# An expert mask broadcast through a DRAM scratch in place of selector products and copies

### What does this kernel compute?

```python
def _L0_ffn_ref(x, Wr, W1s, b1s, W2s, b2s, W1p, b1p, W2p, b2p):
    B, S, D, F, E, K = (8, 512, 64, 256, 8, 2)
    shared = gelu(x @ W1s + b1s) @ W2s + b2s
    rw = jax.nn.softmax(x @ Wr, axis=-1)
    topw, topi = jax.lax.top_k(rw, K)
    topw = topw / jnp.sum(topw, axis=-1, keepdims=True)
    mask = jnp.sum(jax.nn.one_hot(topi, E, dtype=topw.dtype) * topw[..., None], axis=-2)
    h = gelu(jnp.einsum('bsd,edf->bsef', x, W1p) + b1p)
    priv = jnp.einsum('bsef,efd->bsed', h, W2p) + b2p
    routed = jnp.einsum('bsed,bse->bsd', priv, mask)
    return shared + routed
h = _L0_tok_ref(x, ...)
h = h + _L0_attn_ref(_layernorm(h), ...)
h = h + _L0_ffn_ref(_layernorm(h), ...)
```

### Which lines change?

`maskT` holds the eight rows of the mask in 32 bits. A transfer writes it to a DRAM scratch of 8 x 512; eight transfers read it back, each one row of 512 repeated on 64 partitions, two for a pair. The selector products, their constants and copies, and the split of the mask go. The scheduler's lengths, priorities and parameters are other ones, so the order on every engine changes; it also sees the transfers as steps of their own.

```diff
 STAGE = [
...
-    ("dve", 4, 3.45, ["pool3"]), ("pool", 4, 1.0, ["dve4"]), ("pool", 8, 1.5, ["pool4"]), ("dve", 5, 1.2, ["pool4"]), ("act", 9, 1.3, ["pool8"]),
...
+    ("dve", 4, 4.84, ["pool3"]), ("pool", 4, 1.02, ["dve4"]), ("pool", 8, 1.62, ["pool4"]), ("dve", 5, 1.3, ["pool4"]), ("act", 9, 1.43, ["pool8"]),
...
-         ("route", 0, "T", "dve", 0), ("route", 3, "U", "dve", 3)] + [("spread", j, f"S{j % 2}", "dve", j) for j in range(PAIRS)]
+         ("route", 0, "T", "dve", 0), ("route", 3, "U", "dve", 3)]
...
-URGENT = {
...
-          ("up", "act", 0): -5.3, ("up", "pe", 0): 10.3}
+URGENT = {("conv", "pool", 0): 2.1, ("down", "act", 0): 27.4, ("down", "pe", 0): -1.5, ("fold", "dve", 0): -1.7,
...
+          ("sum", "dve", 0): 114.7, ("sum", "pool", 0): -3.2, ("up", "act", 0): 397.5, ("up", "pe", 0): -1.5}
 YOUNGER = 0
-RANKED = 3.381
+RANKED = 1.746
 FILL = 0.6
-HOP = 0.15
+HOP = 0.05
+TAIL = {"pe": 0.16, "dve": 0.08, "act": 0.11, "pool": 0.0, "sp": 0.0}
+BEGIN = {"pe": 5.0, "act": 10.0, "dve": 10.7, "pool": 8.5, "sp": 10.0}
 FILLER = 0.22
 SWITCH = 1.3
+TILED = 0.1
+FORMS = {"down": 1, ("stage", 7): 2, "spread": 3, ("route", 3): 4}
...
-        add("route", g, "dve", 2, 1.25, ("route", "act", 1), ("route", g - 1, "pe", 3))
+        add("route", g, "dve", 2, 0.9, ("route", "act", 1), ("route", g - 1, "pe", 3))
         add("route", g, "pe", 3, 0.25, ("route", "dve", 2))
-        add("route", g, "dve", 3, 0.4, ("route", "pe", 3), ("spread", g - 1, "pe", PAIRS - 1))
+        add("route", g, "dve", 3, 0.45, ("route", "pe", 3), ("spread", g - 1, "sp", 0))
+        add("spread", g, "sp", 0, 2.2, ("route", "dve", 3), ("spread", g - 1, "sp", PAIRS))
         for j in range(PAIRS):
-            add("spread", g, "pe", j, 0.25, ("route", "dve", 3), ("sum", g - 1, "dve", j),
-                *([("spread", "pe", j - 1)] if j else []))
-            add("spread", g, "dve", j, 0.6, ("spread", "pe", j))
+            add("spread", g, "sp", j + 1, 3.0, ("spread", "sp", j), ("sum", g - 1, "dve", j))
...
-            add("sum", g, "dve", j, 0.8, ("down", "pe", 2 * j + 2), ("spread", "dve", j), pair("pool", j - 2), pair("dve", j - 1))
+            add("sum", g, "dve", j, 0.8, ("down", "pe", 2 * j + 2), ("spread", "sp", j + 1), pair("pool", j - 2), pair("dve", j - 1))
...
-    ("ident", P), ("hmask", HEADS), ("vmask", 2 * C), ("pri", BUCKETS), ("iota", E), ("sel", PAIRS * P),
+    ("ident", P), ("hmask", HEADS), ("vmask", 2 * C), ("pri", BUCKETS), ("iota", E),
...
-        ms = sb("ms", [P, GB, 2, E], F16)
-        maskT = sb("maskT", [16, TOK], F16)
+        maskT = sb("maskT", [E, TOK])
...
+            def spread(g):
+
+                sp.wait_ge(s["maskT"], g + 1)
+                for j in range(PAIRS if g > 0 else 0):
+                    sp.wait_ge(s[f"mbc{j}"], 32 * g)
+                sp.dma_start(mask_d, maskT[:, :]).then_inc(s["mask_out"], 16)
+                sp.wait_ge(s["mask_out"], 16 * (g + 1))
+                for j in range(PAIRS):
+                    if g > 0:
+                        sp.wait_ge(s["z"], PAIRS * (g - 1) + j + 1)
+                    for half in range(2):
+                        row = bass.AP(mask_d.tensor, (2 * j + half) * TOK, [[0, C], [1, TOK]])
+                        sp.dma_start(mbc[C * half:C * half + C, j, :], row).then_inc(s[f"mbc{j}"], 16)
+
+            def store(g):
+
                 sp.wait_ge(s["ot"], g + 1)
                 sp.dma_start(out[GB * g:GB * g + GB].rearrange("b t c -> t b c"), ot(g)[:, :, :]).then_inc(stored[g], 16)
+
+            spread(0)
+            for g in range(1, GROUPS):
+                spread(g)
+                store(g - 1)
+            store(GROUPS - 1)
...
-                    act.activation(sel16[:, :, :].rearrange("p j k -> p (j k)"), sec("sel", PAIRS * P, 16), ACT.Copy).then_inc(
-                        s["consts16"], 1)
...
-                    mchain.link(dve.tensor_tensor(mask[:, :, :], oh2[:, :, 0, :], oh2[:, :, 1, :], ALU.add))
-                    mchain.link(dve.tensor_copy(ms[:, :, 0, :], mask[:, :, :]))
-                    dve.tensor_tensor(ms[:, :, 1, :], mask[:, :, :], ms[:, :, 0, :], ALU.subtract).then_inc(s["ms"], 1)
+                    dve.tensor_tensor(mask[:, :, :], oh2[:, :, 0, :], oh2[:, :, 1, :], ALU.add).then_inc(s["mask"], 1)
 
                 elif k == 3:
                     dve.wait_ge(s["maskt_ps"], g + 1)
                     if g > 0:
-                        dve.wait_ge(s["mbc_ps"], PAIRS * g)
-                    dve.tensor_copy(maskT[:, :], U16[0:16, 0:TOK]).then_inc(s["maskT"], 1)
-
-            def spread(g, j):
-                if g > 0:
-                    dve.wait_ge(s["z"], PAIRS * (g - 1) + j + 1)
-                dve.wait_ge(s["mbc_ps"], PAIRS * g + j + 1)
-                dve.tensor_copy(mbc[:, j, :], S[:, j % 2, :]).then_inc(s["mbc"], 1)
+                        dve.wait_ge(s["mask_out"], 16 * g)
+                    dve.tensor_copy(maskT[:, :], Ub[0:E, 0:TOK]).then_inc(s["maskT"], 1)
 
             def sum_pair(g, j):
                 dve.wait_ge(s["mm2"], STEPS * g + 3 + 2 * j)
-                dve.wait_ge(s["mbc"], PAIRS * g + j + 1)
+                dve.wait_ge(s[f"mbc{j}"], 32 * (g + 1))
...
-                    pe.wait_ge(s["ms"], g + 1)
+                    pe.wait_ge(s["mask"], g + 1)
                     for b in range(GB):
-                        ins = pe.transpose(U16[0:16, P * b:P * b + P], ms[:, b, :, :].rearrange("p k e -> p (k e)"), ident16[:, :])
+                        ins = pe.transpose(Ub[0:E, P * b:P * b + P], mask[:, b, :], ident)
                     ins.then_inc(s["maskt_ps"], 1)
                     lend("U", "maskT", g + 1)
-
-            def spread(g, j):
-                take(f"S{j % 2}")
-                pe.wait_ge(s["maskT"], g + 1)
-                pe.matmul(S[:, j % 2, :], sel16[:, j, :], maskT[:, :], start=True, stop=True).then_inc(s["mbc_ps"], 1)
-                lend(f"S{j % 2}", "mbc", PAIRS * g + j + 1)
...
+    aps.append(nc.dram_tensor("mask_dram", (E, TOK), F32, kind="Internal").ap())
```

### Where does the old version spend its time?

One profiled execution on the slowest core, in us unless ns is written; L12 is line 12 of the kernel. 1 busy time (PEld: TensorE's weight loads), 2 busy tenths in 40 slices (PEclk: granted clock), 3 DMA queues, 4 the chain that ended last, 5 costly groups with the idle time before them and its releaser, 6 DMA issues.

```text
span 188.7 us, 3050 instructions
## 1 busy us (share of the span) xinstructions
PE 165.9 (88%) x970; PEld 97.6 (52%) x970; DVE 130.4 (69%) x440; ACT 108.7 (58%) x178; POOL 88.8 (47%) x117
## 2 busy tenths in 40 slices
PE   0769969988868499999999999999999999999961
PEld 0768957978656399334754343666233523232210
DVE  0557866987789869969977886576895179251731
ACT  2041331107167835998696768797767666776530
POOL 6598294825559666374036445021844026500541
PEclk9978795599999957999999999999999999999996
DMA  5998000000000000000000001000001000010001
GB/s 161 402 433 283 3 2 0 0 0 5 0 2 0 0 0 0 5 0 0 3 0 0 3 2 28 0 3 0 0 0 30 3 0 0 2 28 3 0 0 28
DMA packets 4815, 6.75 MB, mean 36 GB/s; under 512 B 2240, under 2 KB 4288, under 8 KB 4672
## 3 DMA queue, kind: packets, MB, share of 16 engines
q1 hardware_dynamic: 4656, 6.23, 9.0%
q10 hardware_dynamic: 144, 0.33, 0.7%
HBM read 6.04 MB, written 0.52 MB: 35 GB/s over the span
## 4 chain that ended last, share of the span: by engine, by line
PE 71%; DVE 15%; ACT 4%; DMA 3%; issue 3%; POOL 1%; POOLq 1%; ACTq 0%; DVEq 0%
PE Y L1087 18%; PE H L1021 10%; PE H L1022 8%; PE H L1235 6%; PE Tb L1198 5%; PE Tb L1178 4%; PE S L1157 4%; DMA x_taps<-in_xp_dram 3%; PE S L1053 3%; PE S L1166 2%; PE Ub L1029 2%; PE Ub L1147 2%; DVE yhat L801 1%; ACT xT L617 1%; PE S L1021 1%
## 5 line engine op out<-in xcount | busy, mean ns | idle before, releaser
L626 ACT ACTIVATE g_ring<-H,early,w_inv 128x512 f32<-128x512 f32 x72 | 54.1, 775 | 23.9 <-PE H L1022 15.1
L1087 PE MATMUL Y<-g_ring,late 128*64 128x512 f32 x144 | 38.3, 616 | 0.0
L1235 PE MATMUL H<-ones_mean 128*128 128x128 f32 x190 | 34.0, 339 | 4.6 <-POOLq L516 4.6
L539 POOL TENSOR_TENSOR rr<-vv,nhalf 128x4 f32<-128x4 f32 x16 | 16.5, 1035 | 41.2 <-DVE vv L971 26.8
L1235 PEld LDWEIGHTS H<-ones_mean 128*128 128x128 f32 x190 | 30.9, 248 | 5.7 <-POOLq L516 4.6
L552 POOL TENSOR_TENSOR zsum<-zsum,zt 128x512 f32<-128x512 f32 x16 | 20.3, 1269 | 19.4 <-DVE zt L850 19.0
L1021 PE MATMUL H<-xT,w_hi 128*128 128x512 f16 x72 | 27.6, 384 | 0.3 <-ACT g_ring L626 0.3
L1022 PE MATMUL H<-xT,w_lo 128*128 128x512 f16 x72 | 27.3, 379 | 0.0
L1021 PEld LDWEIGHTS H<-xT,w_hi 128*128 128x128 f16 x72 | 7.4, 103 | 21.2 <-issue 17.0
L850 DVE SCALAR_TENSOR_TENSOR zt<-Y,early,mbc 128x512 f32<-128x512 f32 x16 | 12.0, 751 | 6.4 <-PE Y L1087 5.6
L843 DVE COPY mbc<-S 128x512 f32<-128x512 f32 x16 | 11.0, 687 | 7.9 <-PE S L1053 7.9
(11 more groups left out here) (175 smaller groups left out, 293.4 us busy)
## 6 DMA issues: line engine op xcount, KB each, us to landing
x_taps<-in_xp_dram SPq DMA_DIRECT2D x4, 640.0 KB, 10.3
late<-in_late_dram SPq DMA_DIRECT2D x1, 1792.0 KB, 12.3
early<-in_early_dram SPq DMA_DIRECT2D x1, 647.0 KB, 8.1
scan<-in_scan_dram SPq DMA_DIRECT2D x1, 576.0 KB, 9.0
out_dram<-ot SPq DMA_DIRECT2D x4, 128.0 KB, 2.0
stem<-in_stem_dram ACTq DMA_DIRECT2D x1, 320.0 KB, 4.2
```

The source lines that it names most:

```text
L539: pool.tensor_tensor(out_ap, in_ap, exponent, ALU.pow).then_inc(s[done], 1)
L626: act.activation(g_ring[:, n % 4, :], H[:, n % 2, :], ACT.Gelu, bias=early[:, col:col + 1], scale=w_inv[:, 4:5] if shared else w_inv[:, 5: ...
L1087: ins = pe.matmul(Y[C * half:C * half + C, bank_, :], w, g_ring[:, (CHUNKS * g + n) % 4, :], start=opens, stop=(k == 0 or not opens), skip ...
L1235: pe.matmul(H[:, 0, 0:P], ones_mean[:, :], ones_mean[:, :], start=True, stop=True)
```

### What were the times without the change?

| | |
|---|---|
| median of three runs | 191.01 us (190.54 to 192.16) |
| the profiled execution's own time | 190.52 us |
| its span | 188.7 us |
| TensorE busy, with fillers (190 products, 34.0 us) | 165.9 us, 88% |
| VectorE busy | 130.4 us, 69% |
| ScalarE busy | 108.7 us, 58% |
| GpSimd busy | 88.8 us, 47% |
| DMA | 6.75 MB, 16 engines busy mainly in the first fifth |
| chain that ended last, by engine | PE 71%, DVE 15%, ACT 4%, DMA 3%, issue 3% |

### What was expected?

TensorE was taken as the bound from about 60 us, group 0's chain of small steps before. 191.0 less 5.1 for products, plus 0.5 for transposes, gives 186.4; less 2 for orders, 184.4 us, between 179.5 and 189.8.

### What happened to the run time?

Faster: a run takes 5.0% less time than it did.

The kernel after takes 181.91 us (180.43 to 182.90, four runs) beside 190.82 us before in the same comparison: a ratio of 0.9495 with a 95% interval of 0.9431 to 0.9558, 8.9 us by the medians. Ratios are of fast executions alone, without those more than 1.5% above the fastest of their kernel, so a ratio is not always the quotient of two medians.

A forecast was written before the change was run, and what follows sets the result against it.

The forecast's parts named there:

- The products: On TensorE behind 60 us: 16 spreading products taken out, each holding the chain for 0.32 us, take 5.1 us off the bound.
- If nothing else runs dry: Behind 60 us on TensorE: the condition under which a product taken out is worth its time.
- The transposes: Mask transposes on TensorE, 16-bit to 32-bit: four hold the chain 0.44 us instead of 0.32, adding 0.5 us over four groups.
- The copies: On VectorE, not itself the bound: 16 copies of 0.687 us, 11.0 us, go and give the order some room.
- The orders: On all engines, recomputed: a fifth of the fillers' 11 us on the chain, 2 us, turns into products of later groups.
- The round trip: Mask through DRAM: usable some 5 us after transposing, last pair's some 6 us later; hidden by an order that routes early.
- The slower end: Reads one after another on one queue, 18 us; groups 0 and 3 lose about 4 us each: 194 us; slower chance 0.11.

### Why was the prediction right in its direction and short in its sum?

The forecast was 184.4 us, between 179.5 and 189.8; measured were 181.91 us beside 190.82. Below, "the old orders" are the orders of the steps on the engines in the kernel before, "the new orders" those in the kernel after.

- **Main cause.** Most of the gain of 8.9 us is the work taken off TensorE and VectorE, in an order that hides the round trip. In the new orders, putting the 16 spreading products back alone gives 187.31 us in place of 181.91, 5.4 us; putting 16 VectorE operations of a copy's length back alone gives 183.67, 1.8 us; putting both back as they were, with the 16-bit split of the mask and the larger first load, gives 189.03, 7.1 us. (By the ratios to the kernel before, 0.9823, 0.9641 and 0.9883 beside 0.9495, these are 3.3, 1.5 and 3.9%; from the first expert product to the last second one they are 6.3, 2.5 and 8.4 us.) What is left is the new orders: with products and copies in place they bring 1.2% (ratio 0.9883, 0.9829 to 0.9938), about 2.2 us.
- **The products.** The step "TensorE is full behind 60 us, so a product is worth the time that it holds the chain, 0.32 us, 5.1 us in all" is borne out by 5.4 us (6.3 by the ratios), in the orders in which the change runs. From 60 us was too early, as TensorE is busy for 17.07 of 20 us between 60 and 80 in the kernel before, but the first spreading product starts at 97.3 us, where it is full. The worth of a product is not a law of the kernel: with the products and copies struck out of the old orders, and reads that fetch rows of a weight array and wait for no mask, the time fell by 1.05% only (188.97 us). The stretch of the expert products became 3.5 us shorter there (102.2 us from the first expert product to the last second one, in place of 105.7), with four rows of gelu of 0.79 us each on the chain behind 150 us where there had been two: some of TensorE's time was freed in places where ScalarE came next. Part of this was given back by a head that was 3.2 us longer in that profile, with a granted clock of 0.66 beside 0.74 between 25 and 45 us, for a reason that is not shown. "If nothing else runs dry" was the right condition, and in the old orders it did not wholly hold.
- **The transposes.** The term of 0.5 us for the 32-bit transposes was read from the fold, 0.44 us for four, and that is what they hold in the chain after.
- **The copies, the step that failed.** VectorE's 11.0 us of copies were called not the bound and got no term of their own, only "some room". They cost 1.8 us by the medians and 2.5 by the stretch of the expert products. VectorE is busy for 16 to 18 of 20 us between 60 and 100 us, and what stands ahead of a later group's normalisation in its order reaches TensorE through GpSimd and the transposes. With operations of the copies' length put back, TensorE was busy for 18.84 us between 80 and 100, without them for 20.00. The intervals of those two kernels overlap, so the size is less sure than the way it works. This term is most of the 2.5 us between the forecast 184.4 and the measured 181.9.
- **The orders.** They were put at 2 us, a fifth of the fillers' 11 us on the chain, and measured at 2.2 with the products still there. That the number held is luck: the fifth was a guess, and the fillers hold 5.9% of the chain in the profile after, 10.7 us, beside 6.3%, 11.9 us, before. The first expert product starts at 69.2 to 71.3 us in the five profiles with the new orders and at 76.2 to 79.4 in the three with the old. Most of that lead is given back: the old orders have 13 steps of group 1's earlier stages on TensorE ahead of the first expert product, 3 of group 2's and 1 of group 3's, the new ones 10, 2 and none, so more work is left behind it; with the products back it takes 111.3 us from there to the last second product, beside 105.7 before. How much of the earlier start is the order and how much the granted clock (0.77 and 0.74 in the stretches from 10 to 25 and from 25 to 45 us before, 0.97 and 0.84 after) was not taken apart.
- **The round trip.** It was put at some 5 us to the first pair, and the trace shows 5.0 where it is waited for: 1.44 for the write, 0.45 for the issue, 2.96 for the read. In part that is luck, as the write was shorter and the read longer than the 2.0 us that a store lands in. It was said that an order which routes early hides it. That is so: with reads that fetch weight rows and wait for no mask the kernel after takes 180.96 us, a ratio of 0.9496 beside 0.9495. In the new orders the mask's transposes stand behind the first of a group's nine second products on TensorE, so eight are left to cover the transfers; in the old orders they stand behind the fourth. VectorE still waits 8.9 us for reads in three sums, but TensorE is busy for 19.6 to 20.0 of each 20 us between 80 and 160 meanwhile.
- **The slower end.** The strongest way to it was the eight reads running one after another, 18 us in all and 8 us lost. They overlap: eight are issued within 4.9 to 5.5 us, and one lands 2.9 us after its issue in the median. What makes the change slow is the place of the routing: in the old orders the true round trip costs 14.9 us (203.84 beside 188.97), and the kernel is 6.9% slower than before. So in the old orders the transfers lose, in all four groups and not in two, and it is the reordering that lets them gain; a share of 2.2 us for the orders is what they bring with the products still there, not what they are worth to this change.

The page "DMA: Bandwidth & Descriptors" of the Trainium skill, in its section "Anatomy of one DMA — SWDGE (gpsimd) path", puts a fixed cost of about 2.0 us on a transfer that is issued through GpSimd, most of it the receipt that the last byte has landed. The transfers here are issued by SP; the trace's 2.96 us for 128 KB is above that and its 1.44 us for 16 KB below, so the measured durations are used here. The page "DMA: Bandwidth & Descriptors" of the Trainium skill, in its section "Rules for kernel authors", advises to issue a transfer early and to wait for it late, since its fixed setup cost then overlaps; the two ratios of 0.9496 and 0.9495 agree.

### What carries over to other kernels?

A small tile that must appear on many partitions can leave the matrix engine through a DRAM scratch, but the trade is engine time for latency: here 16 products and 16 copies, which cost some 7 us of the kernel's time, for a round trip of 5 us to the first pair. It pays only where the order puts the source early enough, so count what stands on the bound engine between the source and its first use before judging, and give the transfers their length in the scheduler. When an engine is at 80 to 90% next to one at 100%, price what leaves it as well: look for its operations ahead of the next stage's chain, not at its share.

### What did the runs show of the hardware?

- Eight reads of one DRAM row of 2 KB onto 64 partitions each, 128 KB a read, are issued from one queue at 0.6 us each in the median and overlap: 4.92 to 5.54 us for the eight issues, with 2.7 to 3.9 us from an issue to its landing.
- A write of 16 KB to DRAM was seen complete by the issuing queue 1.43 to 1.47 us after its issue, in the four groups of the kernel with the transfers in the old orders, where it was on the chain.
- A 128 x 512 addition from on-chip memory on VectorE took 0.680 us in the median, as long as the copy of the same shape from a product bank (0.691), but single ones took up to 1.765 us.
